# A new order of TensorE's work in the last two heads of an attention

**Trace summary.** How to read it: one execution, slowest core, us unless ns; L and a number is a source line. 1 busy time by engine, 2 the same in 40 slices (tenths; PEclk the granted TensorE clock), 3 DMA queues, 4 the chain that set the end, 5 groups by cost and what they waited for, 6 DMA issues and landing times.

```text
span 388.2 us, 7844 instructions
## 1 busy us (share of the span) xinstructions
PE 376.6 (97%) x2673; PEld 273.5 (70%) x2673; DVE 290.8 (75%) x586; ACT 280.0 (72%) x491; POOL 140.8 (36%) x108
## 2 busy tenths in 40 slices
PE   7999999999999999998999999999999999999996
PEld 2758523223222238997999799999989999876785
DVE  0659788888895225896894988878695887988995
ACT  1241577888878623768986999699796989999822
POOL 0600100000000000055775777669584776661000
PEclk9999999999999999999999999999999999999999
DMA  7913597885430000699898796969969695370000
GB/s 232 413 38 64 104 366 240 276 313 137 135 115 3 0 2 2 223 405 409 306 388 331 247 378 230 405 260 343 385 241 373 233 370 217 100 333 0 0 2 27
DMA packets 12020, 83.90 MB, mean 216 GB/s; under 512 B 2672, under 2 KB 3824, under 8 KB 6112
## 3 DMA queue, kind: packets, MB, share of 16 engines
q1 hardware_dynamic: 11904, 83.54, 59.2%
q10 hardware_dynamic: 96, 0.10, 0.1%
HBM read 79.37 MB, written 0.33 MB: 205 GB/s over the span
## 4 chain that ended last, share of the span: by engine, by line
PE 78%; DVE 7%; DMA 6%; ACT 4%; issue 3%; POOL 1%; SPq 0%; POOLq 0%; ACTq 0%; DVEq 0%
PE ps L1248 25%; PE ps L1276 9%; PE ps L1074 8%; PE ps L1063 7%; PE ps L1040 7%; PE ps L1371 6%; DMA wo<-in_wout 5%; PE ps L1004 4%; PE ps L996 3%; PE ps L1329 3%; DVE arena_b L809 2%; ACT wo_high L574 2%; DMA arena_a<-in_ctx 1%; DVE yw_low L855 1%; PE ps L1313 1%
## 5 line engine op out<-in xcount | busy, mean ns | idle before, releaser
L721 DVE TENSOR_REDUCE small<-ps 128x1 f32<-128x1024 f32 x64 | 75.5, 1220 | 12.8 <-PE ps L1040 11.9
L438 POOL TENSOR_TENSOR wo_low<-wo,wo_high 128x1024 fp32r<-128x1024 f32 x30 | 71.1, 2392 | 30.8 <-DVE yw_low L855 15.5
L525 ACT ACTIVATE arena_a<-ps 128x512 f32<-128x512 f32 x128 | 67.3, 601 | 16.6 <-PE ps L1063 16.3
L1248 PE MATMUL ps<-xT,wg 128*128 128x128 f32 x576 | 67.1, 275 | 0.0
L1248 PEld LDWEIGHTS ps<-xT,wg 128*128 128x128 f32 x576 | 65.7, 192 | 0.0
L1248 PE MATMUL ps<-xT,wx 128*128 128x128 f32 x512 | 59.2, 276 | 0.0
L1248 PEld LDWEIGHTS ps<-xT,wx 128*128 128x128 f32 x512 | 57.8, 192 | 1.2 <-issue 1.2
L809 DVE SCALAR_TENSOR_TENSOR arena_b<-ps,cpar,arena_b 128x127 f32<-128x127 f32 (+2 forms) x168 | 44.3, 339 | 3.0 <-ACT arena_b L550 3.0
L574 ACT ACTIVATE wo_high<-wo 128x1024 fp32r<-128x1024 f32 x32 | 31.9, 1045 | 14.9 <-DMA wo<-in_wout 14.9
L432 POOL TENSOR_TENSOR arena_b<-arena_b,cscol 128x512 f32<-128x512 f32 x32 | 32.3, 1043 | 23.0 <-DMA arena_b<-cs_rows 23.0
L1063 PE MATMUL ps<-arena_b 98*128 98x512 bf16 x128 | 40.0, 382 | 0.5 <-ACT arena_a L525 0.5
(11 more groups left out here) (160 smaller groups left out, 621.7 us busy)
## 6 DMA issues: line engine op xcount, KB each, us to landing
wx<-in_wx SPq DMA_DIRECT2D x8, 2048.0 KB, 7.8
wg<-in_wg SPq DMA_DIRECT2D x8, 2048.0 KB, 8.9
wo<-in_wout SPq DMA_DIRECT2D x8, 2048.0 KB, 8.0
we<-in_we SPq DMA_DIRECT2D x8, 1024.0 KB, 10.2
arena_b<-cs_rows SPq DMA_DIRECT2D x8, 1024.0 KB, 8.3
arena_a<-in_ctx SPq DMA_DIRECT2D x2, 1024.0 KB, 12.6
wg<-in_wbc SPq DMA_DIRECT2D x1, 2048.0 KB, 11.3
wo<-in_wbc SPq DMA_DIRECT2D x1, 2048.0 KB, 8.9
```

The lines of the kernel that those rows point to most:

```text
L438: pool.tensor_tensor(wo_l[:, 2 * q:2 * q + 2], wo_v[:, 2 * q:2 * q + 2], wo_h[:, 2 * q:2 * q + 2], ALU.subtract).then_inc(wol_ready, 1)
L525: act.activation(pb[:, b % 8], ps[:, score_bank(s, b), :], ACT.Exp, scale=SCALE).then_inc(probs, 1)
L721: dve.tensor_reduce(mx[:, c:c + 1], ps[:, 2 * (c % 2):2 * (c % 2) + 2, :], AX.XY, ALU.max).then_inc(row_maxed, 1)
L1248: last = pe.matmul(ps[:, banks + b // HB, P * (b % HB):P * (b % HB) + P], w[:, b, k], xT[:, k], start=k == 0, stop=k == KC - 1)
```

**Timings so far.**

- time, median of 3 runs: 389.21 us (388.52 to 389.95)
- the profiled execution: 390.23 us, span 388.2 us
- TensorE busy: 376.6 us (97%)
- VectorE busy: 290.8 us (75%)
- ScalarE busy: 280.0 us (72%)
- chain that ended last, share by engine: PE 78%, DVE 7%, DMA 6%, ACT 4%
- granted TensorE clock: 1.0

**Computes.**

```python
q = (query @ Wq).reshape(b, sq, NUM_HEADS, HEAD_DIM).transpose(0, 2, 1, 3)
k = (key @ Wk).reshape(b, sk, NUM_KV_HEADS, HEAD_DIM).transpose(0, 2, 1, 3)
v = (value @ Wv).reshape(b, sk, NUM_KV_HEADS, HEAD_DIM).transpose(0, 2, 1, 3)
k = jnp.repeat(k, rep, axis=1)
v = jnp.repeat(v, rep, axis=1)
scores = jnp.einsum('bhqd,bhkd->bhqk', q, k) * scale
probs = jax.nn.softmax(scores, axis=-1)
out = jnp.einsum('bhqk,bhkd->bhqd', probs, v)
out = out.transpose(0, 2, 1, 3).reshape(b, sq, DIM)
return out @ Wo
...
x = x + _L0_xattn_ref(_layernorm(x, axis=-1), ctx_4096, ctx_4096, L0_xattn_Wq, L0_xattn_Wk, L0_xattn_Wv, L0_xattn_Wo)
```

**Change tried.** TensorE's instructions of the last two heads get a new order. The two sums by `combine` move: that of heads 0 to 3 into head 6, ahead of its last column, that of heads 4 to 6 behind column 8 of head 7. Columns of head 7 are issued in threes ahead of a product. `by_token(0)` goes between columns 1 and 2 of head 7, and the first step of the projection moves behind the last product. VectorE divides heads 0 to 3 before it copies the second sum.

```diff
--- before.py
+++ after.py
@@ -749,13 +749,13 @@
 
             dve.wait_ge(combined, 1)
             dve.tensor_copy(csb[:, 0], ps[:, 0, :]).then_inc(comb_copied, 1)
-            dve.wait_ge(combined, 2)
-            dve.tensor_copy(csb[0:96, 1], ps[0:96, 3, :]).then_inc(comb_copied, 1)
             tokens = ps[:, 2, :].rearrange("p (r j c) -> p r j c", r=REP, j=4)
             by_kv = [otok[:, 256 * f:256 * f + 256].rearrange("p (j r c) -> p r j c", j=4, r=REP) for f in range(2)]
             rden0 = rden[:, 0:16].rearrange("p (r j o) -> p r j o", r=REP, o=1)
             rden1 = rden[:, 16:28].rearrange("p (r j o) -> p r j o", r=REP, o=1)
             normalize(by_kv[0], tokens[:, :, :, 0:HD], rden0, tokens[:, :, :, HD:HD + 1], 0)
+            dve.wait_ge(combined, 2)
+            dve.tensor_copy(csb[0:96, 1], ps[0:96, 3, :]).then_inc(comb_copied, 1)
             take_features(0, slice(0, 2))
             normalize(by_kv[1][:, :, 0:3], tokens[:, :, 0:3, 0:HD], rden1, tokens[:, :, 0:3, HD:HD + 1], 1)
             take_features(1, slice(2, 3))
@@ -1115,21 +1115,6 @@
                 product(i, s, 2)
                 if turns is not None:
                     rows(i + 2, (s + 2) % SLOTS, 2)
-
-            def quarter(i, s, grp, filler=None):
-
-                columns(i, s, 4 * grp)
-                columns(i, s, 4 * grp + 1)
-                if grp in (1, 2):
-                    product(i, s, grp - 1)
-                elif grp == 0:
-                    product(i - 1, (s + 2) % SLOTS, 3)
-                if filler is not None:
-                    filler(0)
-                columns(i, s, 4 * grp + 2)
-                columns(i, s, 4 * grp + 3)
-                if grp == 3:
-                    product(i, s, 2)
 
             pe.wait_ge(const_set, 7)
             n_v = 3
@@ -1168,7 +1153,6 @@
                                             - (KQ_LOADS - KQ_REST) * ((u + 2) % SLOTS == 0))
                     head_rest(t * 3 + u, u, turns)
                     head_start(t * 3 + (u + 1), (u + 1) % SLOTS)
-            head_rest(KVH - 2, (KVH - 2) % SLOTS)
 
             def combine(f, js):
 
@@ -1209,24 +1193,63 @@
                     last.then_inc(attn_psum, 1)
 
 
-            i, s = KVH - 1, (KVH - 1) % SLOTS
+            i, s = KVH - 2, (KVH - 2) % SLOTS
+            last_i, last_s = KVH - 1, (KVH - 1) % SLOTS
+            columns(i, s, 4)
+            columns(i, s, 5)
+            rows(last_i, last_s, 4)
+            columns(i, s, 6)
+            rows(last_i, last_s, 5)
+            product(i, s, 0)
+            columns(i, s, 7)
+            columns(i, s, 8)
+            rows(last_i, last_s, 6)
+            columns(i, s, 9)
+            rows(last_i, last_s, 7)
+            columns(i, s, 10)
+            columns(i, s, 11)
+            product(i, s, 1)
+            columns(i, s, 12)
+            columns(i, s, 13)
+            columns(i, s, 14)
+            pe.wait_ge(row_maxed, 8 * last_i + 7)
+            combine(0, (0, 1, 2, 3))
+            columns(i, s, 15)
+            pe.wait_ge(probs, i * NKB + 14)
+            maxima_to_rows(last_i, s)
+            product(i, s, 2)
+
             pe.wait_ge(row_maxed, 8 * KVH)
-            quarter(i, s, 0)
-            combine(0, (0, 1, 2, 3))
-            quarter(i, s, 1)
+            columns(last_i, last_s, 0)
+            columns(last_i, last_s, 1)
+            by_token(0, P)
+            columns(last_i, last_s, 2)
+            columns(last_i, last_s, 3)
+            product(i, s, 3)
+            for b in (4, 5, 6):
+                columns(last_i, last_s, b)
+            product(last_i, last_s, 0)
+            columns(last_i, last_s, 7)
+            columns(last_i, last_s, 8)
             combine(1, (0, 1, 2))
-            by_token(0, P)
-            quarter(i, s, 2)
+            for b in (9, 10, 11):
+                columns(last_i, last_s, b)
+            product(last_i, last_s, 1)
+            columns(last_i, last_s, 12)
+            columns(last_i, last_s, 13)
             by_feature(0, (0, 1))
+            columns(last_i, last_s, 14)
             by_token(1, 96)
+            columns(last_i, last_s, 15)
+            product(last_i, last_s, 2)
+            product(last_i, last_s, 3)
+            by_feature(1, (2,))
             pe.wait_ge(ld_woa, 16)
-            quarter(i, s, 3, filler=project_attention)
-            by_feature(1, (2,))
-            product(i, s, 3)
+            project_attention(0)
+            last_by_token()
             project_attention(1)
-            last_by_token()
+            by_feature(2, (3,))
             project_attention(2)
-            by_feature(2, (3,))
             project_attention(3)
 
 
```

**Effect.** The kernel needs nearly the same time, 0.41% less.

The changed kernel takes 387.9 us against 389.58 us for the kernel before (medians of 22 runs each, measured side by side). The ratio is 0.9959, with a 95% interval of 0.9945 to 0.9974: 1.6 us less (0.0041 x 389.58).

What follows compares the result with a forecast made beforehand. The prediction took TensorE, waiting only for ScalarE's exponentials, to set the attention's end. Taking 2.2 us out before the last product and giving back about 0.4 in the tail nets 1.8: about 387.4, predicted 387.5 us, range 386.6 to 388.5.

Steps and rivals of the forecast that it cites:

- The first product of head 7 keeps its time, with more work behind it: Head 7's first product still starts near 129.3, set by ScalarE, with the transposes and one column more (about 0.2 us) behind it.
- The middle becomes 2.2 us shorter: From head 7's first to last product, 8.6 us before: moved work and less waiting together take out 2.2 us.
- the term of 0.4 us: Between head 7's first and last product: three columns issued ahead save some 0.4 us of waiting.
- The tail grows by about 0.4 us: Behind the last product: the first projection step (1.04 us) moves in, covering waits of 0.60 and 0.38 us; growth about 0.4.
- ScalarE starved by the moved work: Last two heads: sum and transposes starve ScalarE by their full 1.06 + 0.66 us, the strongest way to a slower time.
- The slower case: Sum and transposes starve ScalarE fully and the tail's projection step is exposed whole (0.9): 389.6 us; slower given 0.04.
- The net of 1.8 us: Whole kernel: 2.2 us saved up to the last product, about 0.4 given back by the tail, giving about 387.4 us.

**Why the prediction came out where it did.**

The forecast was 387.5 us (its sum, 389.21 less a saving of 1.8, gives 387.4), in a range of 386.6 to 388.5; the kernel took 387.9 us, a ratio of 0.9959 (0.9945 to 0.9974) to the kernel before, or 1.6 us less. The stretch from head 6's column 4 to the residual add shows the same 1.60 us (27.13 to 25.53).

The main cause: no arithmetic was removed, but TensorE's independent work (the sum of heads 0 to 3, the transposes to tokens, a step of the projection) moved into places where TensorE waited for ScalarE's exponentials, ScalarE's copy or VectorE's last copy, and the columns (the score products that feed ScalarE's exponentials) moved forward so that the moved work did not hold ScalarE up. The stretch has three parts: the front up to the first product of head 7 with the values, the middle up to its last product, and the tail up to the residual add. The full change takes 1.60 us off the stretch. With the sums moved and the columns further ahead, but the end from column 12 of head 7 on as before, it is 0.74 us. The new end of head 7, called the new tail here, with the projection step behind the last product, brings the other 0.86 us.

- **The first product of head 7 keeps its time, with more work behind it: right in the outcome, not in its reason.** The step said that the moved sum and transposes would delay the exponentials only a little and that ScalarE would still set this product. It starts 12.97 us behind head 6's column 4 before and 12.90 after, and waits 0.47 and 0.45 us for ScalarE. But with the sums and transposes moved alone it starts at 13.73, which is 0.76 us later and not a little; only with the columns issued further ahead as well is it back at 12.89. The forecast had given that order of columns another job, in the next point, so that the product kept its time was luck as far as the reason goes.
- **The middle becomes 2.2 us shorter: right in kind, too large.** From head 7's first to its last product it was 8.63 us before and 6.82 after, 1.81 less. The step that failed is the term of 0.4 us (of terms that add up to at least 2.25) that three columns issued ahead were to save there in waits. There was no wait to save: TensorE counts as busy for 8.63 of 8.63 us before, and 6.82 of 6.82 after, and the chain of waits stays on it from end to end. What the middle lost is the moved work alone, as the chain has it before: the transposes to tokens 0.59, the projection step 0.88 and a transpose back 0.26, together 1.73, and 0.1 for the one column fewer (ten columns take 2.37 us of the chain before, nine take 2.27 after). Where the columns' order does save a wait is the front: with the sums moved and the old end of head 7, it takes the front from 13.73 to 12.89 us, and the middle only from 8.15 to 7.97.
- **The tail grows by about 0.4 us: nearly right.** It grew by 0.28 (5.53 to 5.81), though 1.14 us of work came into it (0.88 + 0.26). The projection step stands beside ScalarE's last copy (136.73 beside 136.71), and the last two steps run on for 1.88 us, where the kernel before waited 0.38 us for VectorE's copy ahead of the last.
- **ScalarE starved by the moved work: the danger named was real, but only without the columns' order.** The slower case was that the moved sum and transposes hold ScalarE up by their whole length, 1.7 us. With the sums' places alone the first product of head 7 waits 1.07 us for ScalarE, and the stretch grows by 0.28 us.
- **The net of 1.8 us: near, in part by luck.** Against the forecast the middle gave 0.39 us less, the front 0.07 more, and the tail took 0.12 less: 1.60 instead of 1.8. The forecast also started from 389.21 us, the median of three runs; over 22 runs the kernel before takes 389.58, and that 0.37 us is nearly the whole distance between the 387.5 forecast and the 387.9 measured.
- **What the forecast left out: its terms depend on each other.** It priced front and tail each by itself. The sums' places alone cost 0.28 us and the columns' order alone 0.10, but both together save 0.74. The new tail alone saves 0.30, where its work in the middle and in the tail promised 0.86: ScalarE has idled 2.4 us for columns in the middle, then runs six exponentials in 3.05 us back to back, and the last product waits for the last of them. Taking 1.14 us from TensorE there shortens the middle only by 0.57. Behind the new columns' order the same tail saves 0.86, and the middle shrinks by the full 1.15 us (8.88 to 7.73 with the old places of the sums, 7.97 to 6.82 with the new ones). It makes no difference (26.83 and 26.84 us) whether the transposes stand between the last four columns or ahead of them.

The changed kernel has used this up: its last four exponentials run back to back until 135.52, and the last product starts at 135.57, just when TensorE is done with the product before it. Taking more of TensorE's work out of the middle would therefore probably gain little unless ScalarE, which still idles 1.1 us there for columns (0.50 + 0.44 + 0.17), gets them earlier. That is argued from the trace; no run shows it.

A word on the busy time, since the page shows TensorE at 97% before and after. In the stretch it is busy 25.68 of 27.13 us before and 24.95 of 25.53 after, so the idle time falls by 0.87 us and the time by 1.60. The other 0.73 us was shown as busy, though the instructions are the same. The Trainium skill ("Trainium Kernel Development and Optimization", Performance Expectations) calls matmul busy time a bad metric for how close a kernel is to roofline, because matmuls are pipelined. The trace agrees in so far as the busy time here is no fixed price of the work: it fell by those 0.73 us. The chain of waits is the better view here: it left TensorE for exponentials at two places before head 7's first product, and again for a copy ahead of the last projection step; after the change it stays on TensorE from that product to the end of the attention.

**What to carry to other kernels.**

Where two engines feed each other through a few buffers, place independent work where the chain of waits leaves the full engine, and move the other engine's input forward at the same time; either alone can gain nothing (here 0.28 and 0.10 us lost alone, 0.74 gained together). Before work is taken out of a stretch in which the first engine never waits, look how long the second one would need for its part if it ran back to back: it may end last as soon as the first is shorter (here 1.14 us taken out, 0.57 gained). Compare a stretch between two fixed instructions rather than whole spans, when the start of that stretch alone moves by up to 2 us from one profile to the next.

**What the runs showed that I had not expected.**

The three parts of the stretch repeat to 0.02 us wherever the order around them is the same: the tail was 5.53 us in all four kernels with the old order and 5.80 or 5.81 in all four with the new one, the front of the old order 12.96 to 12.97 three times. So effects of 0.1 us could be read from single profiles, while the interval of the launches is 1.1 us wide (0.9945 to 0.9974 of 389.58 us). An exponential of 128 x 512 takes 0.60 us alone, but six back to back took 3.05 us, 0.51 each: running back to back, ScalarE made up only about 0.09 us for each.
